# Reordering the first twenty microseconds of a two-attention decoder layer: transfers, GpSimd's first root, weight splits and filler transposes

**Profile.** The page is one execution under the profiler, slowest core; times in us unless marked ns, Lnnn a source line. Parts: engine busy times, 40 slices in busy tenths (PEclk is TensorE's granted clock), DMA queues, the critical chain, the costliest instruction groups (busy, mean ns, idle before and its releaser), DMA issues.

```text
span 259.2 us, 4004 instructions; the slowest of 8 cores (255.0 to 259.2 us)
## 1 busy us (share of the span) xinstructions
PE 236.4 (91%) x1346; PEld 162.7 (63%) x1346; DVE 160.2 (62%) x540; ACT 118.7 (46%) x198; POOL 117.7 (45%) x94
## 2 busy tenths in 40 slices
PE   6289999799889989899999999899989999999992
PEld 6288679343657644565934444454569888988881
DVE  2278793855656797899199989538137462333325
ACT  1052443447242530276456658769954442616200
POOL 8921848233649633052950012685353760424203
PEclk9869999979999999999999999999999999999998
DMA  6970085976267575391207774523451342050004
GB/s 159 260 225 18 21 226 147 256 228 149 95 210 155 112 176 71 79 135 18 86 8 194 88 155 50 162 91 92 151 149 52 94 114 81 3 162 0 3 0 162
DMA packets 26100, 30.03 MB, mean 116 GB/s; under 512 B 3544, under 2 KB 15448, under 8 KB 26072
## 3 DMA queue, kind: packets, MB, share of 16 engines
q1 hardware_dynamic: 26080, 29.78, 45.8%
HBM read 23.71 MB, written 5.87 MB: 114 GB/s over the span
## 4 chain that ended last, share of the span: by engine, by line
PE 60%; DVE 20%; issue 8%; POOL 5%; DMA 3%; SPq 2%; ACT 1%; DVEq 0%; POOLq 0%; ACTq 0%
PE proj L896 16%; PE up L1059 10%; PE down L1075 10%; DVE max L793 7%; PE score L1001 4%; DVE cross_row_max L793 4%; PE heads_ps L1026 4%; PE max L973 3%; PE score L1004 3%; PE sums_ps L1026 3%; DMA self_q_stack<-self_q_rows 2%; PE proj L908 2%; POOL cross_k_stack L511 1%; POOL cross_k_stack L509 1%; PE proj L928 1%
## 5 line engine op out<-in xcount | busy, mean ns | idle before, releaser
L793 DVE CUSTOM_DVE_ANT_0 max<-max,mask_q 128x256 f32<-128x256 f32 x128 | 49.9, 456 | 2.2 <-issue 2.1
L643 ACT ACTIVATE probs<-score,padc_f 128x512 f32<-128x512 f32 x56 | 37.3, 691 | 16.7 <-PE score L1004 14.6
L866 DVE CAST hid<-h 128x256 fp32r<-128x256 f16 (+1 forms) x28 | 18.3, 666 | 28.8 <-ACT h L670 17.0
L1059 PE MATMUL up<-xf,w0r 128*128 128x256 f32 (+1 forms) x224 | 32.1, 299 | 1.1 <-ACT h L670 1.1
L538 POOL TENSOR_TENSOR w0r<-stage,w0r 128x1024 fp32r<-128x1024 f32 x8 | 19.5, 2440 | 29.1 <-ACT w0r L589 29.1
L1059 PEld LDWEIGHTS up<-xf,w0r 128*128 128x128 f32 x224 | 29.8, 190 | 3.9 <-issue 2.1
L973 PE MATMUL max<-cross_k_blocks,q 128*128 128x512 f32 x64 | 29.5, 485 | 2.0 <-DVE cross_row_max L793 1.5
L1075 PE MATMUL down<-w1r,hid 128*128 128x512 f32 x128 | 31.1, 393 | 0.0
L670 ACT ACTIVATE h<-up,bias 128x256 f16<-128x256 f32 (+1 forms) x28 | 13.8, 502 | 29.8 <-PE up L1059 22.7
L1075 PEld LDWEIGHTS down<-w1r,hid 128*128 128x128 f32 x128 | 23.5, 188 | 5.1 <-DVE hid L866 0.5
L538 POOL TENSOR_TENSOR w1r<-stage,w1r 128x1024 fp32r<-128x1024 f32 x8 | 19.2, 2406 | 16.4 <-ACT w1r L589 16.4
(11 more groups left out here) (142 smaller groups left out, 385.8 us busy)
## 6 DMA issues: line engine op xcount, KB each, us to landing
stage<-in_w SPq DMA_DIRECT2D x16, 512.0 KB, 4.2
self_q_stack<-self_q_rows SPq DMA_DIRECT2D x12, 256.0 KB, 5.6
cross_q_stack<-cross_q_rows SPq DMA_DIRECT2D x12, 256.0 KB, 6.2
self_q_rows<-q SPq DMA_DIRECT2D x8, 256.0 KB, 3.6
cross_q_rows<-q SPq DMA_DIRECT2D x8, 256.0 KB, 3.0
probs<-in_self_wq SPq DMA_DIRECT2D x2, 512.0 KB, 5.8
x_keep<-in_x SPq DMA_DIRECT2D x4, 256.0 KB, 6.7
stage<-in_ctx_t SPq DMA_DIRECT2D x2, 512.0 KB, 7.4
```

What stands on the lines that cost most here:

```text
L643: act.activation(probs[:, place, u % 4, :], score_bank(A, m, u)[1][:, :], ACT.Exp, bias=pad, scale=A.scale).then_inc(A.exp_done, 1)
L793: mx = dve.tensor_tensor_reduce(one, one, mask_q[m][:, qt, :], 1.0, -FLOOR, ALU.add, ALU.max, A.row_max[:, qt, blk + j, c:c + 1])
L866: dve.tensor_copy(hid[:, n % RING, cols], h16[:, n % 2, cols]).then_inc(hid_ready, 1)
L1059: mm = pe.matmul(up_ps[n % 2][:, t0 * P:t1 * P], w0r[f // 4 % 3][h][:, k, f % 4 * P:(f % 4 + 1) * P], xf[:, k, t0 * P:t1 * P], start=(k == ...
```

**Timings so far.**

| what | before |
| --- | --- |
| time, median of 3 runs | 263.62 us (263.49 to 264.48) |
| span of the profiled execution, slowest core | 259.2 us |
| its own cores | 255.0 to 259.2 us |
| TensorE busy | 236.4 us (91%) |
| VectorE busy | 160.2 us (62%) |
| ScalarE busy | 118.7 us (46%) |
| GpSimd busy | 117.7 us (45%) |
| TensorE's share of the chain that ended last | 60% |

**Task.**

```python
def reference(x, ctx, masks, weights):                 # x: 16 batches of 256 x 512, fp32
    x = x + self_attention(layernorm(x))               # 16 query heads of 32, one key/value head, causal
    x = x + cross_attention(layernorm(x), ctx, masks)  # 32 query heads of 16, 8 key/value groups
    x = x + ffn(layernorm(x))                          # 512 -> 2048 -> 512, gelu, float16 between the parts
    return x
```

**Patch.** The first batch's rows are loaded ahead of all weights, and the biases and masks of cross attention go behind the second batch's rows. GpSimd does the first batch's root before it clears and fills the cross key stacks (`set_ones`), and it does the second of those behind the second root. ScalarE and VectorE split chunk 0 ahead of the transposed rows. VectorE makes its identity copies first, makes the cross masks later (behind the second batch's normalisation), and puts the first `q_low` between the second batch's statistics and its normalisation. The filler transposes fall from 28 to 26 and from 14 to 6.

```diff
-WARM_UP = 28
+WARM_UP = 26
+WARM_AFTER_TURN = 6
...
 SYNC_ORDER = """
-load_chunk 0-1, load_x 0, load_biases C, load_chunk 2, load_biases S, load_x 1, load_chunk 3, load_pad 0, load_chunk 4, stack_k S0,
+load_x 0, load_chunk 0-2, load_biases S, load_x 1, load_biases C, load_chunk 3, load_pad 0, load_chunk 4, stack_k S0,
...
 POOL_ORDER = """
-set_ones 0-1, root S0, bias_residual S0.0, root S1, split_low 3, bias_residual S0.1, bias_residual S1.0-1, query_mask 0-1, split_low 4-9,
+root S0, bias_residual S0.0, set_ones 0, root S1, set_ones 1, split_low 3, bias_residual S0.1, bias_residual S1.0-1, query_mask 0-1, split_low 4-9,
...
 SCALAR_ORDER = """
-turned_high S0.0, split_high 0, turned_high S0.1, split_high 1-2, k_high S0, v_bias S0, q_high S0.0, split_high 3, q_high S0.1,
+split_high 0, turned_high S0.0-1, split_high 1-2, k_high S0, v_bias S0, q_high S0.0, split_high 3, q_high S0.1,
...
 VECTOR_ORDER = """
-norm_stats S0, norm_apply S0, turned_low S0.0, set_idents, split_low 0, turned_low S0.1, set_masks, split_low 1-2, k_low S0, k_spread S0,
-v_for_use S0, norm_stats S1, norm_apply S1, q_low S0.0, max_scan S0.0-1, q_low S0.1, max_scan S0.2-4, turned_low S1.0-1, max_scan S0.5-6,
+set_idents, norm_stats S0, norm_apply S0, split_low 0, turned_low S0.0-1, split_low 1-2, k_low S0, k_spread S0, v_for_use S0,
+norm_stats S1, q_low S0.0, norm_apply S1, set_masks, max_scan S0.0-1, q_low S0.1, max_scan S0.2-4, turned_low S1.0-1, max_scan S0.5-6,
...
                 if A.causal and (m, t) == (0, NT - 1):
-                    keep_warm(WARM_UP // 2)
+                    keep_warm(WARM_AFTER_TURN)
```

**Estimate beforehand.** The prediction took a serial chain from the first batch's rows to the key projection as the bound. Of 7.4 us gained at best, less 0.5 to 1.5 us, about 6.2 us should remain: 263.6 - 6.2 = 257.4 us, range 255.6 to 260.4.

**Effect.** Change in run time: +3.1%.

The changed kernel takes 271.34 us (median of 4 runs, 269.61 to 272.6), the kernel before 263.56 us (median of 4, 262.27 to 264.48): a ratio of 1.0312, 95% interval 1.0235 to 1.0389. It is slower by 3%. The profiled executions have spans of 269.4 and 259.2 us. The ratios and their intervals leave out executions that fell in a slower state of the chip, so they can differ a little from the quotient of two medians.

What follows compares the result with a forecast made beforehand.

Steps and rivals of the forecast that it cites:

- The rows reach VectorE earlier: First batch's rows, loaded first, land about 4.2 us after issue; statistics start at about 5.5 us, 3.5 us earlier.
- The root follows at once: First batch's root on GpSimd, which waited over one microsecond, follows the statistics at once: another 1.2 us earlier.
- The first turns run nearer full clock: TensorE's turns of the first rows, at about 9 us right behind the fillers, save up to 1 us.
- Eight fewer fillers save 1.7 us: TensorE's fillers before the key projection: eight fewer at the slow rate, 0.21 us each, save 1.7 us.
- The key projection comes 7.4 us earlier at best: Start of TensorE's key projection, 18.16 us before: 3.5 + 1.2 + 1.0 + 1.7 = 7.4 us earlier at best.
- The query projection is little delayed: Query projection needs chunk 2 split on both engines; transfers at 275 GB/s should bring it by 11 us, little lost.
- 0.5 to 1.5 us are given back: Loss of 0.5 to 1.5 us: second batch's normalisation behind first `q_low`, and clearing on GpSimd's way to chunk 3.
- A start shifted early travels to the end: TensorE is 91% busy over the whole, so about 6.2 us of the earlier start should arrive at the end.
- The strongest way to the slower side: Early shift eaten by later transfers and stacks; clock 0.50 doubles query projection's 6.01 us; about 266 us; slower 0.04.

**Why the prediction was wrong.**

The main cause of the measured outcome: the change moved GpSimd's clearings, its residual and its split of chunk 3 beside VectorE's on-chip `tensor_scalar` groups, and these two engines hold each other up. On core 1, the slowest after the change, the first batch's key spread (`k_spread`) went from 1.12 to 5.13 us, the second batch's normalisation from 1.01 to 4.02 us, the three instructions of the cross masks from 1.00 to 5.25 us, and the second batch's key spread from 1.13 to 6.26 us (the last on some cores only: 1.13 to 6.47 us over the eight). The first three lie ahead of the first row maximum, for which TensorE waited 7.14 us. What shows it is a run with GpSimd's order exactly as in the change and three waits that only make it start later (its first residual behind the first key spread, the clearing and filling of the second cross key stack behind the cross masks, its second query mask behind the second key spread): 258.47 us instead of 271.34 us.

Point by point:

- The rows reach VectorE earlier. It was forecast that statistics would start at about 5.5 us instead of 9.02, taking the rows' landing from the 4.2 us of the first weight chunk; they started at 3.88 us. Right, and undersized.
- The root follows at once, as GpSimd's clearings no longer stand ahead of it. Right: 5.67 us instead of 12.03 us.
- The first turns run nearer full clock and save up to 1 us. Right: 1.11 us instead of 1.97 us on core 1.
- Eight fewer fillers save 1.7 us. On core 1 this bought nothing: TensorE was idle for 2.79 us behind the six that were left, waiting for VectorE's low part of the turned rows. On the other cores that wait was 0.32 to 2.71 us.
- The key projection comes 7.4 us earlier at best. It came 6.1 us earlier (18.02 to 11.90 us on core 1). What held it was the first weight chunk, whose split now stands ahead of the turned rows on VectorE. It is issued behind the rows and took 7.9 us from issue to landing on that core, where 4.1 us was measured before.
- The query projection is little delayed. It came 5.4 us earlier (22.47 to 17.08 us on core 1). Up to here the mechanism held, apart from the fillers.
- 0.5 to 1.5 us are given back for the second normalisation behind the first `q_low` and for the clearings on GpSimd's way to chunk 3. This is the step that failed. It priced the moved clearings as time on GpSimd's own list only, and every VectorE instruction at its duration before. The three groups ahead of the first row maximum grew by 4.0, 3.0 and 4.25 us on core 1, about 11 us together, and the first row maximum came 3.5 us later than before (28.98 to 32.48 us) instead of several earlier. The second key spread then took another 5.1 us there. These two delays make 8.6 of the 12.2 us by which that core ended later (269.4 against 257.2 us); the rest is not traced to an instruction. The granted clock behind TensorE's long wait, 0.66 over 30 to 40 us instead of 1.00, may be part of it.
- A start shifted early travels to the end. Borne out in the main: with the two engines kept apart, the clearings moved behind later weight splits, and transfers and fillers as in the change, the kernel took 256.46 us, and its slowest core started the first row maximum at 23.77 us and ended at 254.7 us, against 30.47 and 259.2 us on core 5, one of the two slowest before. That the time is near the 257.4 us forecast for the change is in part luck, as it is another kernel and several terms of the sum had other sizes.
- The strongest way to the slower side was the clock: fewer fillers leave it at 0.50 through the query projection, whose 6.01 us double. That was the wrong rival. On core 1 each half of the query projection took 3.13 us, so nothing doubled, and with the fillers put back alone the kernel still took 270.7 us, although the granted clock over 13 to 18 us rose from 0.66 to 1.00. Its 266 us is not the sum of its own terms either: with the early shift eaten, 263.6 + 6.0 gives 269.6 us.

How the loss divides: with one wait alone, which keeps GpSimd's second query mask behind the second key spread, the change took 266.28 us, so that collision is worth about 5.1 us. Protecting the early groups as well brings it to 258.47 us, another 7.8 us (a separate comparison; the kernel before took 263.7 us beside the one and 263.49 us beside the other). And an early loss of this kind needs nothing else of the change: in the kernel before, with GpSimd's clearings moved alone, the time was 268.05 us against 263.7 us.

What stays open is how the early loss divides between the clearings and GpSimd's other work, as no run left the clearings out by themselves. How long the first weight chunk takes to land differs between cores (4.7 to 7.9 us in the change, 5.0 to 8.0 us in the run with one wait more), and that probably decides which groups collide on which core; no run fixed it.

**What to carry to other kernels.**

Before moving work on GpSimd out of dead time, lay its new interval beside VectorE's timeline and look for `tensor_scalar` work between on-chip tiles: where they overlap, do not price VectorE's instructions at their old durations, but allow for each of them the whole of the GpSimd instruction beside it, and now and then of two. Reductions out of PSUM were a safe neighbour: they kept their 1.29 us for two beside a clearing, a split and a residual. Then look for the sign afterwards: the same instruction count with more busy time on VectorE. A wait that delays GpSimd past VectorE's critical group can be worth more than an early start; here three waits turned 3% slower into 1.7% faster.

**What the hardware showed that was not expected.**

- A clearing of a single partition (1x2048) on GpSimd takes as long as one of 97 partitions (1.80 or 1.81 us each in the kernel before, where they stand in dead time), and both held up the normalisation, though they read nothing: its two instructions took 2.00 and 2.10 us.
- The price is lopsided. On core 1 VectorE's busy time rose by 15.3 us (161.4 to 176.7) and GpSimd's by 0.2 us (118.7 to 118.9), as each blocked instruction of VectorE is short (0.16 to 0.54 us) and stood behind one of GpSimd that took 1.2 to 2.4 us. GpSimd was slowed too in places: its first residual took 1.85 us on core 1 and 2.31 us there in the kernel before, against 1.27 us with the engines kept apart.
- A VectorE instruction that waits is not always the next to be served. On core 1 the first instruction of the first key spread started at 15.40 us during the residual, and the clearing that began at 16.17 us still went ahead of it: it took 2.72 us instead of about 0.34. On core 4 the same instruction took 0.98 us and was over at 16.15 us, soon after the residual's end at 16.00 us.
- A collision here is decided by a few tenths of a microsecond. On core 0 the second key spread ended at 41.75 us and GpSimd resumed at 41.88 us, so it took 1.13 us; on core 1 GpSimd had resumed at 42.71 us and the spread began at 43.58 us, so it took 6.26 us. The two cores ended 10.7 us apart, of which 2.9 us were there at the first row maximum already.
